# An attention layer and a mixture of experts on one core: fp32 operands left unsplit, routing one chunk sooner, expert weights split in place

## The diff under test

Attention's x is no longer split, and neither is its second MLP layer: their products are single fp32 matmuls, and the hidden activations keep their fp32 form in four buffers. Row transposes, statistics, row output and routing of a group come one chunk earlier, and the last group's routing steps lie at expert steps 1, 2 and 4. GpSimd splits all expert weights at the start, in place: the raw weights are loaded straight to where their low halves come to stand, with no staging. The eight tail zeroings move from before the last phase to between loads of tiles 4 to 7. Some of the first loads are issued by ScalarE, and x has four input buffers.

```diff
+        def fw_part(e, a, part):
+            at = (2 * a + part) * H
+            return fw[:, e, at:at + H]
...
+            def weights(e):
+                sp.dma_start(fw_part(e, 0, 1).bitcast(F32), FW1[e]).then_inc(fw_loaded[e], 16)
+                sp.dma_start(fw_part(e, 1, 1).bitcast(F32).rearrange("p (c d) -> p c d", c=HB),
+                             FW2[e].rearrange("(c p) d -> p c d", p=P)).then_inc(fw_loaded[e], 16)
+            weights(0)
+            sp.dma_start(xr[:, 2], x_t[2]).then_inc(xr_loaded[2], 16)
+            weights(1)
+            sp.dma_start(xr[:, 3], x_t[3]).then_inc(xr_loaded[3], 16)
+            for e in range(2, E):
+                weights(e)
...
+            def zero_tails(e):
+                row = sp.value_load(tails[0:1, e:e + 1], min_val=0, max_val=ZROW)
+                sp.dma_start(zero_rows(row), zeros[:]).then_inc(sm["tails_zero"], 16)
             sp.wait_ge(dispatched[0], 16 * 2 * GT)
             for n in range(PHASES):
                 if n == PHASES - 1:
-                    zero_tails()
                     sp.wait_ge(sm["prefilled"], 16)
                     sp.wait_ge(sm["tails_zero"], 16 * E)
                 sp.wait_ge(sm["route_ready"], n + 1)
                 sp.wait_ge(dispatched[n + 1], 16 * 2 * GT)
                 for g in range(begins[n], ends[n]):
                     load(g, g % 2)
+                    if TAILS <= g < TAILS + E // 2:
+                        if g == TAILS:
+                            sp.wait_ge(sm["tails_ready"], 1)
+                        zero_tails(2 * (g - TAILS))
+                        zero_tails(2 * (g - TAILS) + 1)
...
-            def weights(n):
-                pool.wait_ge(fst_loaded[n % 2], 16 * (n // 2 + 1))
-                pool.tensor_copy(fw_dst(n, 0), fw_stage(n)).then_inc(sm["fw_hi"], 1)
+            def weights(e, a):
+                if a == 0:
+                    pool.wait_ge(fw_loaded[e], 32)
+                n = 2 * e + a
+                raw = fw_part(e, a, 1).bitcast(F32)
+                pool.tensor_copy(fw_part(e, a, 0), raw).then_inc(sm["fw_hi"], 1)
                 pool.wait_ge(sm["fw_hi"], n + 1)
-                pool.tensor_tensor(fw_dst(n, 1), fw_stage(n), fw_dst(n, 0).bitcast(F32), ALU.subtract).then_inc(sm["fw_lo"], 1)
+                pool.tensor_tensor(fw_part(e, a, 1), raw, fw_part(e, a, 0).bitcast(F32), ALU.subtract).then_inc(sm["fw_lo"], 1)
...
-            for c in range(NCH + 2):
-                if c >= 2:
-                    norm(c - 2)
-                for n in pieces(c):
-                    weights(n)
-                if c >= GC + 2:
-                    dispatch((c - GC - 2) // GC, (c - GC - 2) % GC)
+            for e in range(E):
+                for a in range(2):
+                    weights(e, a)
+                if e in (4, 6, 7):
+                    norm((4, 6, 7).index(e))
+            for g in range(NG - 1):
+                dispatch(g, 0)
+                if GC * g + 3 < NCH:
+                    norm(GC * g + 3)
+                dispatch(g, 1)
+                if GC * g + 4 < NCH:
+                    norm(GC * g + 4)
...
             def x_copy(c):
                 act.wait_ge(sm["xT_ready"], c + 1)
                 wait(act, sm["r_ready"], c - 2)
-                act.copy(xt32[:, c % 3, :], XT_PS[:])
-                wait(act, sm["y_ready"], c - 1)
-                act.copy(xt_h[:, c % 2, :], XT_PS[:]).then_inc(sm["xt_sb"], 1)
+                act.copy(xt32[:, c % 3, :], XT_PS[:]).then_inc(sm["xt_sb"], 1)
             def rows_of(c):
...
             def chunk(c):
                 for b in range(HB):
                     n = HB * c + b
                     act.wait_ge(sm["pre_a"], n + 1)
-                    wait(act, sm["hl_ready"], n - 1)
-                    act.activation(h32[:, b % 2, :], H_PS[b % 2][:], ACT.Gelu_apprx_tanh).then_inc(sm["h_act"], 1)
-                    act.wait_ge(sm["h_act"], n + 1)
                     wait(act, sm["z_ready"], n + 1 - HB)
-                    act.copy(h_h[:, b, :], h32[:, b % 2, :]).then_inc(sm["hh_ready"], 1)
-                    if b == 1 and c + 2 < NCH:
-                        x_copy(c + 2)
+                    act.activation(h32[:, b, :], H_PS[b % 2][:], ACT.Gelu_apprx_tanh).then_inc(sm["h_act"], 1)
+                if c + 2 < NCH:
+                    x_copy(c + 2)
                 if c + 1 < NCH:
                     y_high(c + 1)
-                if c >= 2:
-                    rows_of(c - 2)
-                if c in ROUTING:
-                    softmax_exp(ROUTING[c])
-                    act.preload_act_table_set("gelu_apprx_tanh_and_others")
+                if c >= 1:
+                    rows_of(c - 1)
+                if routed_in(c) is not None:
+                    softmax_exp(routed_in(c))
+                    act.preload_act_table_set("gelu_apprx_tanh_and_others" if c + 1 < NCH else "gelu_and_others")
...
-            x_high(0, 0)
-            rows_of(NCH - 2)
             def sent_back(i):
                 return lambda: act.wait_ge(returned[i], 16 * SQ * GROUP)
-            walk(act, MT, step, {ROUTE3: lambda: act.wait_ge(sm["rt_ready"], NCH),
-                                 ROUTE3 + 1: lambda: rows_of(NCH - 1), ROUTE3 + 3: second_exp,
+            x_high(0, 0)
+            walk(act, MT, step, {1: lambda: rows_of(NCH - 1), 3: second_exp,
...
-            def hidden_low(c, b):
-                dve.wait_ge(sm["hh_ready"], HB * c + b + 1)
-                dve.tensor_tensor(h_l[:, b, :], h32[:, b % 2, :], h_h[:, b, :].bitcast(F32), ALU.subtract).then_inc(sm["hl_ready"], 1)
             def stats(c):
...
+                dve.wait_ge(sm["mv_ready"], QT * (c + 1))
+                wait(dve, sm["nmr_ready"], c)
+                dve.tensor_scalar(var_e[:], mv[:, :, 1], EPS / 4, None, ALU.add).then_inc(sm["ve_ready"], 1)
+                dve.tensor_scalar(nmean[:], mv[:, :, 0], -1.0, None, ALU.mult).then_inc(sm["nm_ready"], 1)
...
-            def chunk(c):
-                routing = c in ROUTING
-                g = ROUTING.get(c)
-                if c + 1 < NCH:
-                    turn_back(c + 1, 0)
-                    turn_back(c + 1, 1)
-                if routing:
-                    route_choice(g, 1)
-                    route_hits(g)
-                    logits(c - 1)
-                hidden_low(c, 0)
-                hidden_low(c, 1)
-                if routing:
-                    route_ranks(g)
-                    route_slots(g)
-                if c + 2 < NCH:
-                    x_split(c + 2)
-                hidden_low(c, 2)
-                if c >= 1 and not routing:
-                    logits(c - 1)
-                hidden_low(c, 3)
-                if routing:
-                    route_exponents(g)
-                if c + 1 < NCH:
-                    y_low(c + 1)
-                if c + 1 in ROUTING:
-                    route_choice(ROUTING[c + 1], 0)
-                if c + 2 < NCH:
-                    turn_in(c + 2)
-                if routing and g >= 1:
-                    route_tiles(g - 1)
+            def residual(c):
                 dve.wait_ge(sm["z_ready"], HB * (c + 1))
                 wait(dve, sm["rt_ready"], c)
                 dve.scalar_tensor_tensor(out=rt[:], in0=Z_PS[:], scalar=sgl[:, 2:3], in1=xt32[:, c % 3, :],
                                          op0=ALU.mult, op1=ALU.add).then_inc(sm["r_ready"], 1)
+            def chunk(c):
+                g = routed_in(c)
+                if c + 1 < NCH:
+                    turn_back(c + 1, 0)
+                    turn_back(c + 1, 1)
                 if c >= 1:
+                    if g is None and c >= 3:
+                        route_weights(routed_in(c - 1))
                     stats(c - 1)
                     aggregate(c - 1)
-                if routing:
-                    route_weights(g)
+                    logits(c - 1)
+                if g is not None:
+                    route_choice(g, 0)
+                    route_choice(g, 1)
+                    route_hits(g)
+                if c + 1 < NCH:
+                    y_low(c + 1)
+                if g is not None:
+                    route_exponents(g)
+                elif c >= 5:
+                    route_tiles((c - 5) // GC)
+                if c + 2 < NCH:
+                    turn_in(c + 2)
+                if c == NCH - 1:
+                    first_tile()
+                residual(c)
+                if g is not None:
+                    route_ranks(g)
+                    route_slots(g)
+            def first_tile():
+                dve.wait_ge(sm["fw_lo"], NFW)
+                dve.wait_ge(sm["route_ready"], 1)
+                held.extend(expert_of(g) for g in range(2))
+                weights1(0, 0, held[0])
+                weights2(0, 0, held[0])
+                dve.wait_ge(sm["pre_a"], HB * NCH)
+                weights1(1, 1, held[1])
+                x_low(0, 0)
+                meta(0, 0)
...
             logits(NCH - 1)
```

(110 more changed lines are left out.)

111 lines of the change are left out of this document (42 added, 69 removed).

## What the kernel has to compute

```
lam = exp(-exp(nu_log) + 1j*exp(theta_log));  gamma = sqrt(1 - |lam|^2)
Bu = x @ (gamma * (B_re + 1j*B_im)).T                  # 32 complex states
states = scan over the sequence of  s = lam*s + Bu
y = real(states @ (C_re + 1j*C_im).T) + x @ D_mat.T
attn = x + sigmoid(res_logit) * (gelu_tanh(y @ W1) @ W2)   # 128 -> 512 -> 128
x1 = layernorm(x + attn)
logits = x1 @ Wg; probs = softmax(logits); two best of 8 experts per token
out = sum over the two of  prob * (gelu(x1 @ W1[e] + b1[e]) @ W2[e] + b2[e])
result = layernorm(x1 + out)
```

## Where the time went without the edit

| | |
|---|---|
| timed runs, median | 371.14 us (370.22 to 372.06) |
| profiled execution, span | 385.0 us, its own time |
| TensorE matmul busy | 275.6 us (72%) |
| VectorE busy | 278.8 us (72%) |
| ScalarE busy | 233.1 us (61%) |
| GpSimd busy | 226.1 us (59%) |
| chain that ended last, by engine | VectorE 41%, issue 20%, TensorE 15%, GpSimd 9%, DMA 5%, ScalarE 4% |

### One profiled run, no edit

The page is one execution under the profiler, slowest core; times in us unless marked ns, Lnnn a source line. Parts: engine busy times, 40 slices in busy tenths (PEclk is TensorE's granted clock), DMA queues, the critical chain, the costliest instruction groups (busy, mean ns, idle before and its releaser), DMA issues.

```text
span 385.0 us, 5368 instructions
## 1 busy us (share of the span) xinstructions
PE 275.6 (72%) x1329; PEld 225.6 (59%) x1329; DVE 278.8 (72%) x791; ACT 233.1 (61%) x498; POOL 226.1 (59%) x281
## 2 busy tenths in 40 slices
PE   1467998699867739339643039999999999962940
PEld 1234776377535429239533029999999999941410
DVE  2999889999984978409931027999999999930680
ACT  2406665577753756508731037999999999950461
POOL 4888156638867767710677724666666766671460
PEclk9999999789979968958986558999999999995885
DMA  3633203101101122120222213222222222115732
GB/s 103 197 95 115 78 1 109 56 0 49 43 28 48 43 69 64 42 56 22 58 88 99 95 63 104 84 83 86 82 85 81 68 84 83 61 43 207 282 103 82
DMA packets 27189, 31.19 MB, mean 81 GB/s; under 512 B 4632, under 2 KB 22560, under 8 KB 27160
## 3 DMA queue, kind: packets, MB, share of 16 engines
q1 hardware_dynamic: 22328, 20.89, 18.0%
q0 software_dynamic: 4832, 9.97, 7.7%
HBM read 16.99 MB, written 13.86 MB: 80 GB/s over the span
## 4 chain that ended last, share of the span: by engine, by line
DVE 41%; issue 20%; PE 15%; POOL 9%; DMA 5%; ACT 4%; DVEq 1%; another core or an unknown queue 1%; SPq 1%; ACTq 0%; POOLq 0%
DVE h_l L928 8%; DVE wuse L891 7%; POOL slots_d L448 5%; DVE h_h L924 4%; PE bank L1028 3%; PE bank L1030 3%; PE bank L1029 3%; DVE work L693 2%; DVE h_l L697 2%; POOL results_d L454 2%; PE bank L1170 2%; PE bank L1178 1%; ACT fw L616 1%; DVE xt_l L914 1%; DMA late<-slots_d 1%
## 5 line engine op out<-in xcount | busy, mean ns | idle before, releaser
L454 POOL DMA_INDIRECT results_d<-work,dest x87 | 88.7, 1019 | 54.6 <-ACT work L590 34.1
L448 POOL DMA_INDIRECT slots_d<-rows,slot_i x64 | 66.6, 1040 | 38.6 <-DVE rows L830 19.4
L574 ACT ACTIVATE h<-bank,buse 128x384 f32<-128x384 f32 x116 | 67.8, 584 | 32.8 <-issue 21.5
L928 DVE TENSOR_TENSOR h_l<-h,h_h 128x384 fp32r<-128x384 f32 x116 | 64.5, 556 | 27.4 <-ACT h_h L579 23.6
L1028 PE MATMUL bank<-h_h,wuse 128*128 128x384 f32 (+1 forms) x148 | 60.5, 409 | 3.9 <-DVE h_l L697 1.6
L1028 PE MATMUL bank<-xt_h,wuse 128*128 128x384 f32 x116 | 42.2, 364 | 26.1 <-issue 20.2
L1029 PE MATMUL bank<-h_l,wuse 128*128 128x384 f32 (+1 forms) x148 | 53.3, 360 | 0.0
L1030 PE MATMUL bank<-h_h,wuse 128*128 128x384 f32 (+1 forms) x148 | 53.2, 360 | 0.0
L520 ACT ACTIVATE h<-bank 128x512 f32<-128x512 f32 x32 | 19.0, 595 | 38.3 <-DVE h_l L697 18.8
L891 DVE CAST wuse<-fw 128x1024 fp32r x58 | 40.0, 691 | 1.4 <-issue 1.4
L1029 PE MATMUL bank<-xt_l,wuse 128*128 128x384 f32 x116 | 40.8, 352 | 0.0
(11 more groups left out here) (213 smaller groups left out, 610.4 us busy)
## 6 DMA issues: line engine op xcount, KB each, us to landing
late<-slots_d SPq DMA_DIRECT2D x29, 195.0 KB
late<-in_L_ffn_W_dram SPq DMA_DIRECT2D x16, 256.0 KB, 2.8
work<-in_L_attn_x3d_dram SPq DMA_DIRECT2D x8, 256.0 KB, 3.3
rows<-results_d SPq DMA_DIRECT2D x4, 512.0 KB, 5.1
work<-results_d SPq DMA_DIRECT2D x4, 512.0 KB, 8.5
out_dram<-fw SPq DMA_DIRECT2D x8, 256.0 KB, 2.3
slots_d<-zeros SPq DMA_DIRECT2D x9, 195.0 KB, 4.1
results_d<-work,dest POOLq DMA_INDIRECT x87
```

What stands on the lines that cost most here:

```text
L448: pool.indirect_dma_start(out=slots_d, out_offset=bass.IndirectOffsetOnAxis(ap=slot_i[:, k, i:i + 1], axis=0), in_=rows[:, k, i, :], in_of ...
L454: pool.indirect_dma_start(out=results_d, out_offset=bass.IndirectOffsetOnAxis(ap=dest[:, SQ * g + q:SQ * g + q + 1], axis=0), in_=yo[:, g ...
L574: act.activation(h32[:, b % 2, 0:SLOTS], H_PS[b % 2][:, 0:SLOTS], ACT.Gelu, bias=buse[:, k, b:b + 1]).then_inc(sm["gelu_b"], 1)
L928: dve.tensor_tensor(ht_l[b], h32[:, b % 2, 0:SLOTS], ht_h[b].bitcast(F32), ALU.subtract).then_inc(sm["hbl_ready"], 1)
```

## On the chip

Faster: a run takes 4.7% less time than it did.

| | before | after |
|---|---|---|
| timed runs, median | 371.04 us (370.22 to 372.06) | 354.08 us (352.43 to 354.82) |
| ratio | | 0.9533, 95% interval 0.9483 to 0.9583 |
| profiled execution, span | 385.0 us | 353.1 us |
| GpSimd busy | 226.1 us (59%) | 235.0 us (67%) |
| VectorE busy | 278.8 us (72%) | 246.3 us (70%) |

The kernel gains 17 us. Ratios count only runs in the faster of two states that executions fall into (within 1.5% of the fastest run of the same kernel); medians are of all runs.

The account below looks back on a forecast made before the run. The prediction took tile 9's start, behind group 3's dispatch and the zeroed tails, as the bound. Tile 9 35 us sooner, of which 28 us were taken, gave 343 us against 371.04 before, range 332 to 356.

Parts of the forecast that it names:

- Faster, by less VectorE work and earlier routing: Chunks before the experts: four 0.74 us subtractions leave VectorE, 12.5 us instead of 13.6; group 2 dispatched by 140; faster 0.94.
- TensorE gains little: TensorE in the chunks: gains little or loses, one fp32 product being two 0.75 us records against three of 0.42.
- Group 3's weights stay behind the tiles that wait for group 2: Expert step 4: weights still come behind those tiles, 18 to 20 us between dispatches; group 3's dispatch from 159 to 180.
- Tile 9 at 190 us against 225, 35 us sooner: Expert tiles: tile 9, needing group 3's dispatch and the eight zeroed tails, starts at 190 against 225, 35 us sooner.
- took 7 us off: Profile against timed runs: profiled execution 14 us longer, part suspected in the SyncE gap, so 28 of 35 us taken.
- The twenty tiles after it and the final sums stay as they are: Kernel's end: the twenty tiles after tile 9 and the final sums stay unchanged.
- Where 28 us became 17: Whole kernel: 28 us is the gain forecast, taken from tile 9's 35 us sooner start.
- the share put on the zeroings: Tail zeroings ahead of tile 9: now between loads 4 to 7, mostly under dispatch, though they may delay those tiles.
- The other side, TensorE bound at 15 us a chunk with tiles held up by the zeroings: Rival: fp32 chunks 15 us or more, tails about 4 us each delay tiles 5 to 8; about 375 us; slower 0.04.

## Review

### Why the prediction was right, and where it was not

**The cause of the 17 us.** The kernel got faster because group 3's dispatch, the last one, ended 21 us sooner, and not because the zeroings moved. GpSimd's queue sets the end in both kernels. It dispatches the rows of four groups in order, and only then sends back the results of 29 tiles, 87 sends without a pause; the final sums follow. Between a second profile of the kernel before (369.0 us) and the profile after (353.1 us) that end moves from 207.8 to 186.8 us, 21.0 us sooner; the sends take 130.8 us instead of 125.4, 5.4 us more; the rest behind them is 35.2 against 35.6 us. That makes the 15.9 us between the spans. Moving only group 3's routing forward, in the old kernel, closed GpSimd's wait of 19.6 us and gave 355.1 us; in the new kernel it cut the wait of 21.5 us to 4.3 and gave 338.6 us. That the queue and not the tiles set the end is shown by putting six sends into the wait ahead of the dispatch in the new kernel: the last tile was done 2.8 us later, the last send 7.3 us sooner, and the kernel took 348.3 us.

**Faster, by less VectorE work and earlier routing: right.** The forecast took 12.5 us a chunk instead of 13.6 and group 2's dispatch done at 140 us. The residual sums, one a chunk, came 12.9 us apart (37.0 to 127.2 in seven chunks; 12.2 in the first six, as the last also has the first tile's work on VectorE), and the dispatch ended at 143.6. The precision change alone, on the old schedule, gave 12.7 us a chunk, a last dispatch 4.7 us sooner and 365.8 us; by medians that is 6 of the 17 us. The earlier routing, the weights split in place and the new places of the last group's steps were not run apart; the other 11 us are theirs together.

**TensorE gains little: right as far as the rows go.** The forecast had two records of 0.75 us for an fp32 product; in the second layer they are of 0.63 us. TensorE's busy time fell only from 273.0 us (second profile) to 270.6, and with the precision change alone it was 276.1.

**Group 3's weights stay behind the tiles that wait for group 2: right.** The forecast had its dispatch from 159 to 180 us, and it ran from 165.1 to 186.8: the first dispatch started 22.8 us after group 2's last, where 18 to 20 had been taken (20.4 in the kernel before). It ended 6.8 us later than forecast.

**Tile 9 at 190 us against 225, 35 us sooner: a misread wait.** The forecast took VectorE's wait of 21.5 us, up to 225.5, for tile 9's wait for group 3 and for the eight zeroings. The waiting instruction belongs to tile 6, whose rows had long been there, and TensorE and ScalarE stood still with VectorE, for nothing that the profile shows; tile 9 came at 241.6 in that execution. In the second profile of the same kernel the gap is not there, VectorE comes to tile 9 at 215.5, 7.7 us after the dispatch ends, and the zeroings are out before that end. In the changed kernel it comes to tile 9 at 193.6, 6.8 us after the dispatch. So tile 9 came 21.9 us sooner, nearly all of it the dispatch's 21.0, and the zeroings' new place was worth at most 1 us: moving them alone in the old kernel gave 370.2 us, no gain that can be told. The forecast suspected that the gap was partly the execution's own and took 7 us off; 13 would have been right.

**"The twenty tiles after it and the final sums stay as they are": the step that failed.** It puts the sends behind the last dispatch at nothing. The tiles did stay, at 4.85 us each, and the final sums too, but not the sends: 130.8 us against 125.4, which took 5.4 us back. In the profile after, the last tile is done at 296.0 us and the last send at 317.9; VectorE and ScalarE wait over 30 us. When group 3's dispatch ends, the results of six tiles are waiting already (seven in the second profile of the kernel before), and GpSimd never catches up. The first profile hid this: its gap let GpSimd catch up, and it waited 34.1 us for tiles there.

**Where 28 us became 17.** Tile 9 gained 21.9 us and not 28, which is 6 us less; the longer sends took 5.4 us more. That the measured time lies in the range, near its upper end, is in part luck: the earlier dispatch was forecast for the right reason, but the share put on the zeroings came from a gap that was one execution's, and the sends behind the last dispatch, which set the end, were not in the sum.

**The other side, TensorE bound at 15 us a chunk with tiles held up by the zeroings: did not happen.** A chunk took 12.9 us. Putting the zeroings back into one block in the changed kernel gave 351.8 us, no slower; there tiles 5 to 8 came only 0.2 to 0.5 us sooner.

**Why a send is longer than 0.96 us.** Beside tiles a send lasts up to 1.65 us, and 0.96 where VectorE is idle. With the weight copies of VectorE nearly left out the sends averaged 1.01 us, and the kernel took 336.9 us. As a different instruction of two inputs the copies still cost, 1.13 us a send, and 1.21 with the hidden cast changed too. The 5.4 us more than in the kernel before are a matter of timing, as far as is known: both kernels do the same copies, seventeen sends last above 1.5 us after the change and ten before it, and with the zeroings put back into one block it is ten again and the sends take 125.0 us. Why the changed kernel falls into the longer pattern is open. The Trainium skill says in SBUF — State Buffer, section "SBUF: two separate sides", that VectorE and GpSimd share a pair of ports as an exclusive lock, and that GpSimd cannot write its descriptors while a copy of VectorE in a two-port mode holds it. The sends above 1.5 us agree with it, as each ends 0.11 to 0.13 us behind a weight copy; the mode of a copy is in no trace here. Which of the other VectorE instructions cause the 1.1 to 1.3 us sends no run here separates.

**The version that beats both** is the changed kernel with group 3's choice, ranks and slots ahead of expert step 1 and its weights ahead of step 2: 338.6 us, ratio 0.905 (0.897 to 0.913). Sends of one tile ahead of the last dispatch added nothing that can be told from it (337.0 us). What is left is GpSimd without a pause: 87 sends in 131 us, behind a dispatch that ends at 169.8.

### What to carry to other kernels

Where one engine does all of its queue in order, count what it still has to do behind its last wait, and compare that with the end of its producers: a queue that looks idle in one profile may have caught up only through a stall. Take a second profile when the profiled time is some per cent above the timed ones, before any gap in it is priced. Count which tile the instruction behind a gap belongs to, and look whether other engines stand still without a cause beside it: both would have shown that the 21.5 us were no wait for tile 9. And look for work that waits for the wrong thing: a few small routing instructions placed behind a tile's load kept GpSimd waiting for 20 us, and moving them alone (355.1 us, ratio 0.959) gained about as much as the whole change (354.1 us, ratio 0.953).

### What the runs showed of the hardware

One execution can hold a gap that others of the same kernel do not: TensorE, ScalarE and VectorE stood still for 18 us in the middle of tile 6, and SyncE's eight small transfers with a register load each took 28 us in place of 8, while GpSimd sent on at one send in 1.26 us. What held them up is open. Sends of GpSimd fell into step with the tiles, 1.63, 1.09 and 1.16 us with 0.3 us between them, 4.8 us in all, the same as a tile, so that GpSimd stayed 28 us behind for thirteen tiles; the same 87 sends took 130.8 us in one kernel and 125.0 in another that differs in eight small transfers. And a copy turned into a two-input instruction did not free GpSimd: sends of 1.13 to 1.21 us against 1.01 with the copies left out.
